# Two graph layers on eight cores: rows of x, adjacencies, weights and output stored by partition

**Profile.** One profiled execution on the slowest core, in us unless ns is written; L12 is line 12 of the kernel. 1 busy time (PEld: TensorE's weight loads), 2 busy tenths in 40 slices (PEclk: granted clock), 3 DMA queues, 4 the chain that ended last, 5 costly groups with the idle time before them and its releaser, 6 DMA issues.

```text
span 77.8 us, 1237 instructions; the slowest of 8 cores (76.5 to 77.8 us)
## 1 busy us (share of the span) xinstructions
PE 72.1 (93%) x440; PEld 64.5 (83%) x440; DVE 57.1 (73%) x171; ACT 32.3 (42%) x62; POOL 23.8 (31%) x27
## 2 busy tenths in 40 slices
PE   4999399999999999999999999999999999999930
PEld 4998388899787899999978879998888888899920
DVE  0098426997979964999886999498988978974540
ACT  0600338197999727200578886000055050315300
POOL 4026000013598000000579999400600000207300
PEclk9999999999999999999999999999999999999998
DMA  0899988589899995550000000000000000000673
GB/s 7 277 104 300 343 174 70 112 303 279 147 236 304 355 328 190 132 188 20 0 0 0 4 0 0 0 0 0 0 0 8 0 0 0 0 4 0 202 249 88
DMA packets 6102, 8.60 MB, mean 111 GB/s; under 512 B 336, under 2 KB 3536, under 8 KB 6096
## 3 DMA queue, kind: packets, MB, share of 16 engines
q1 hardware_dynamic: 5680, 8.00, 37.1%
q10 hardware_dynamic: 416, 0.52, 2.9%
HBM read 7.48 MB, written 1.05 MB: 110 GB/s over the span
## 4 chain that ended last, share of the span: by engine, by line
PE 84%; DMA 9%; POOL 1%; issue 1%; DVE 1%; POOLq 0%
PE ps L671 79%; DMA wq_sb<-wq_cols 9%; PE ps L678 3%; PE ps L689 1%; DVE x L661 1%; POOL ident L242 0%; PE ps L867 0%; POOL ones L238 0%; PE ps L843 0%; PE ps L839 0%; POOL ident L239 0%; PE ps L835 0%; POOLq L242 0%; POOL neg_half L240 0%; POOLq L967 0%
## 5 line engine op out<-in xcount | busy, mean ns | idle before, releaser
L215 POOL TENSOR_TENSOR rstd<-ve,neg_half 128x4 f32<-128x4 f32 x3 | 3.5, 1176 | 27.3 <-DVE ve L407 27.3
L231 POOL TENSOR_TENSOR adj_in<-adj_in,mask_all 128x512 f32<-128x512 f32 x8 | 10.1, 1302 | 1.0 <-DVE xn L427 1.0
L671 PE MATMUL ps<-vl,Ph 128*128 128x256 f32 x32 | 7.9, 281 | 0.0
L671 PE MATMUL ps<-vh,Ph 128*128 128x258 f32 x32 | 7.9, 282 | 0.0
L848 PE MATMUL ps<-ones 128*128 128x128 f32 x38 | 6.6, 356 | 1.0 <-POOL ones L238 1.0
L848 PEld LDWEIGHTS ps<-ones 128*128 128x128 f32 x38 | 6.4, 269 | 1.0 <-POOL ones L238 1.0
L236 POOL TENSOR_TENSOR x<-sv,x 128x256 f32<-128x256 f32 x4 | 3.0, 745 | 13.6 <-ACT sv L319 13.5
L671 PE MATMUL ps<-hTh,sTh 128*128 128x512 f32 x16 | 6.5, 404 | 0.0
L463 DVE TENSOR_TENSOR ps<-ps,adjT_in 128x512 f32<-128x512 f32 x8 | 5.4, 695 | 1.4 <-ACT ps L293 1.4
L671 PE MATMUL ps<-hTl,sTh 128*128 128x512 f32 x16 | 6.3, 396 | 0.0
L671 PEld LDWEIGHTS ps<-vh,Ph 128*128 128x128 f32 x32 | 6.1, 190 | 0.0
(11 more groups left out here) (149 smaller groups left out, 201.9 us busy)
## 6 DMA issues: line engine op xcount, KB each, us to landing
adjT_in<-adjT SPq DMA_DIRECT2D x2, 1024.0 KB, 15.6
adj_in<-adj SPq DMA_DIRECT2D x2, 1024.0 KB, 17.1
x_in<-x SPq DMA_DIRECT2D x1, 512.0 KB, 6.8
wqkT_sb<-wqkT SPq DMA_DIRECT2D x1, 512.0 KB, 8.7
mask_all<-nodemask SPq DMA_DIRECT2D x2, 256.0 KB, 16.8
out<-x SPq DMA_DIRECT2D x2, 256.0 KB, 2.7
out<-x SPq DMA_DIRECT2D x4, 128.0 KB, 2.1
wq_sb<-wq_cols SPq DMA_DIRECT2D x1, 262.0 KB, 7.2
```

Source lines behind the costliest of these rows:

```text
L215: nc.gpsimd.tensor_tensor(rstd[:], ve[:], neg_half[:], ALU.pow).then_inc(rstd_sem, 1)
L231: nc.gpsimd.tensor_tensor(adj_t, adj_t, mask_all[n.number][:], ALU.mult).then_inc(adjm_ready, 1)
L671: mm = nc.tensor.matmul(out_ap, stationary, moving, start=begins and i == 0, stop=ends and i == len(pairs) - 1)
```

**Timings so far.**

| what | us |
|---|---|
| median of 3 runs | 80.34 |
| lowest and highest | 79.28, 81.38 |
| the profiled execution, its own time | 79.54 |
| its span (first to last instruction, slowest core) | 77.8 |
| spans of the eight cores | 76.5 to 77.8 |
| TensorE busy | 72.1 (93%) |
| VectorE, ScalarE, GpSimd busy | 57.1, 32.3, 23.8 |
| bytes moved by DMA on that core | 8.60 MB in 6102 packets |

**Computes.**

```python
# x (16, 512, 256), adj (16, 512, 512), nodemask (16, 512), all float32
def layer0(x, adj):                       # h in, attention over neighbours
    q, k, v = x @ Wq.T + bq, x @ Wk.T + bk, x @ Wv.T + bv
    w = adj * exp(q @ k.T)
    return (w / sum(w, axis=2)) @ v

def layer1(x, adj, mask):
    q, k = split(x @ Wqk); v = x @ Wv1
    agg = adj @ (k * mask[:, :, None])
    w = mask * sum(q * agg, axis=-1) / sqrt(256)
    return softmax(w, axis=1)[:, :, None] * v

h = maximum(layernorm(x), 0); x = x + layer0(h, adj)
h = maximum(layernorm(x), 0); x = x + layer1(h, adj, mask)
```

**Modification.** Every array whose rows are tiled is read or written with `(p t)` in place of `(t p)`: the four rows (two for `wvT` and `wv1`, four for `wqkT`) that one partition takes lie one behind the other in memory. The host puts the arrays into that order before the launch and turns the output back afterwards. What lies in each tensor on the chip is the same as before, and so is every instruction after the loads. `wq_cols`, `wk`, `bv` and `nodemask` lie as they did.

```diff
-    x_rows = x.rearrange("b (t p) d -> b p t d", p=P)
-    adj_rows = adj.rearrange("b (t p) j -> b p t j", p=P)
-    adjT_rows = adjT.rearrange("b (t p) i -> b p t i", p=P)
-    out_rows = out.rearrange("b (t p) d -> b p t d", p=P)
+    x_rows = x.rearrange("b (p t) d -> b p t d", p=P)
+    adj_rows = adj.rearrange("b (p t) j -> b p t j", p=P)
+    adjT_rows = adjT.rearrange("b (p t) i -> b p t i", p=P)
+    out_rows = out.rearrange("b (p t) d -> b p t d", p=P)
...
-            sp.dma_start(wvT_sb[:], wvT.rearrange("(k p) d -> p k d", p=P)).then_inc(wv_landed, DMA)
+            sp.dma_start(wvT_sb[:], wvT.rearrange("(p k) d -> p k d", p=P)).then_inc(wv_landed, DMA)
             sp.dma_start(x_in[1][:], x_rows[1]).then_inc(x_landed[1][0], DMA)
-            sp.dma_start(wqkT_sb[:], wqkT.rearrange("(k p) d -> p k d", p=P)).then_inc(wqk_landed, DMA)
+            sp.dma_start(wqkT_sb[:], wqkT.rearrange("(p k) d -> p k d", p=P)).then_inc(wqk_landed, DMA)
...
-                    sp.dma_start(wv1_sb[:], wv1.rearrange("(k p) d -> p k d", p=P)).then_inc(wv1_landed, DMA)
+                    sp.dma_start(wv1_sb[:], wv1.rearrange("(p k) d -> p k d", p=P)).then_inc(wv1_landed, DMA)
...
+    def rows_by_partition(a):
+        return np.reshape(np.swapaxes(np.reshape(a, (*a.shape[:-2], -1, P, a.shape[-1])), -3, -2), a.shape)
+    def rows_by_tile(a):
+        return np.reshape(np.swapaxes(np.reshape(a, (*a.shape[:-2], P, -1, a.shape[-1])), -3, -2), a.shape)
```

More of the change, by code:

```diff
@@ L955 @@
     shared = {
-        "wk": np.reshape(by_partition(L0_gnn_Wk_w), (P, -1)), "wvT": np.transpose(L0_gnn_Wv_w), "bv": L0_gnn_Wv_b,
-        "wqkT": np.transpose(L1_gnn_Wqk), "wv1": L1_gnn_Wv,
+        "wk": np.reshape(by_partition(L0_gnn_Wk_w), (P, -1)), "wvT": rows_by_partition(np.transpose(L0_gnn_Wv_w)), "bv": L0_gnn_Wv_b,
+        "wqkT": rows_by_partition(np.transpose(L1_gnn_Wqk)), "wv1": rows_by_partition(L1_gnn_Wv),
     }
@@ L963 @@
         wq_cols = np.concatenate([np.reshape(a, (P, -1)) for a in (wq_bq, bk, mask)], axis=1)
-        own = {"x": x[mine], "adj": adj[mine], "adjT": np.transpose(adj[mine], (0, 2, 1)), "nodemask": nodemask[mine],
+        own = {"x": rows_by_partition(x[mine]), "adj": rows_by_partition(adj[mine]),
+               "adjT": rows_by_partition(np.transpose(adj[mine], (0, 2, 1))), "nodemask": nodemask[mine],
                "wq_cols": wq_cols}
@@ L971 @@
     result = run_bass_kernel_spmd(nc, in_maps, core_ids=list(range(CORES)))
-    return np.concatenate([r["out"] for r in result.results], axis=0)
+    return np.concatenate([rows_by_tile(r["out"]) for r in result.results], axis=0)
```

**Estimate beforehand.** TensorE was taken to bound the kernel, holding 84% of the span in the chain of waits. The only gain counted was 0.4 us at the start: 80.34 - 0.4 = 79.9 us, range 78.5 to 81.4.

**After the run.** The edit saved 0.73% of the run time.

| | before | after |
|---|---|---|
| median of 20 runs, us | 79.34 | 78.74 |
| lowest and highest, us | 79.14, 81.38 | 78.28, 79.40 |
| the profiled execution, us | 79.54 | 79.14 |
| its span, slowest core, us | 77.8 (core 4) | 77.4 (core 2) |
| mean span of its eight cores, us | 77.2 | 76.5 |

The changed kernel takes 0.9927 of the time before, 95% interval 0.9908 to 0.9946: 0.58 us less. Ratios and their intervals compare fast runs alone, so they differ a little from the quotient of the medians. The 20 runs also put the starting point lower than the three that were known ahead: 79.34 us and not 80.34.

A forecast was written before the change was run, and what follows sets the result against it.

The forecast's parts named there:

- TensorE bounds the middle: From 13.0 to 36.0 us TensorE is busy for 23.00 of 23.00 us; cheaper adjacency and second-layer weight transfers remove nothing.
- The early loads win a third of the 1.3 us of idle time, 0.4 us: Before the first real matmul: longer runs free DMA engines shared with wq_cols and wk; at most 1.3 us, put at 0.4.
- The reading from one core: At the start: TensorE idle for 1.3 us until wq_cols lands, 7.24 us after its issue at 1.68 us.
- I count no change in them: At the end: single-tile stores remain runs of 1 KB, now 4 KB apart in memory; no change counted.
- The absolute time: Whole kernel: 80.34 - 0.4 = 79.9 us, 0.5% less.
- The way to slower: Start: second x and wqkT hold engines, wq_cols 1 us later, first transposed adjacency late; 82.1 us; slower by over 2%: 0.10.
- The late adjacency: First transposed adjacency, landing at 21.3 us for use at 22.0, comes 1.5 us later, past 0.7 us slack, adding 0.8.

**Why the prediction was off.**

The forecast was a small gain, 0.4 us, all of it at the start of the kernel. The measured gain is 0.58 us (0.7%, interval 0.5 to 0.9%), and most of it is at the end.

**Main cause.** The change turns the store of two tiles, 256 runs of 1 KB, into 128 runs of 2 KB (a run is a stretch of bytes that lie one behind the other in memory). This store stands directly ahead of the last two one-tile stores, and behind it, in 1 KB runs, they land later. The time from the last VectorE instruction to the end of the span fell from 3.37 to 2.77 us. With 2 KB runs in the two-tile stores alone, and nothing else changed, it was 2.73 us and the kernel took 0.9945 of the time before; with the two-tile store of the last graph left out it was 2.70 us. With the new addresses but runs of 1 KB it was 3.44 us, and nothing was gained (0.9997).

The delay is only in part a queue in front of the DMA engines. Over the eight cores the last store took 2.46 us from issue to landing before and 1.87 after; 0.21 us of the 0.59 went while its packets moved, and 0.32 between its last packet and its landing. The neighbour matters too. With the loads alone changed and the stores still in runs of 1 KB, one core (core 0) finished 1.2 us after its neighbour (core 1) and had an ending of 2.6 us, as short as any with 2 KB. So what was shown is that two-tile stores in runs of 1 KB, on all cores at once, lengthen the ending; whether it is the core's own store or its neighbour's that does it was not separated.

**TensorE bounds the middle: right.** From the first product to the last VectorE instruction it is 65.6 us before and after. Longer runs for adjacencies and wv1 alone, over half of the loaded bytes, gave 1.0001. (In the profiles of other kernels single cores reached 66.5 us.)

**The early loads win a third of the 1.3 us of idle time, 0.4 us: the gain is there, smaller than put in, and its path wasn't shown.** With all loads changed and the output as before the kernel gained 0.28 us (ratio 0.9965, interval 0.9946 to 0.9985), and the adjacencies and second-layer value weights by themselves gained nothing. By difference it belongs to x, wvT and wqkT; which of them, and by which wait, was not separated. The reading from one core hid how loose this term is: `wq_cols` took 5.7 to 7.2 us to land on the eight cores of the one profile before, and TensorE's idle time ahead of its first product was 0 to 1.3 us. On two of these cores `wq_cols` had landed 0.85 and 0.35 us before the first product, which followed the warm-up matmuls without a gap; there an earlier landing wins nothing. The warm-ups ended anywhere from 6.9 to 8.4 us.

**"I count no change in them" for the stores at the end: this step failed.** The prediction looked at the one-tile stores alone, whose runs stay 1 KB, and put their change at nothing. It left out the two-tile store, whose runs do become longer and which was issued 0.6 us before the next one, while landing takes over 2 us, so that the stores are under way together. The description of the change had the same gap: it calls every instruction after the loads unchanged, and the stores do change. The missing term measured 0.45 us (with the output alone changed the kernel took 0.9944 of 79.51 us). The two parts alone add up to 0.45 + 0.28 = 0.73 us; the 0.58 us of both together is within their intervals. That the forecast saving of 0.4 us lies near the measured 0.58 is luck: the term that was counted came out smaller, and the one that carried most of the gain was put at nothing.

**The absolute time.** 79.9 us was 80.34 less 0.4. The base was the median of three runs that spread from 79.28 to 81.38 us; over 20 runs it is 79.34 us. So the figure forecast lies above the kernel before, and that 1.0 us of base is more than any term of the sum. The profiled execution's own 79.54 us was already a hint.

**The way to slower** (long runs hold the engines, `wq_cols` lands 1 us later, the first transposed adjacency comes too late) did not happen: with all loads changed `wq_cols` took 6.1 us in the mean of the cores, against 6.3 before. The late adjacency can happen, though: in the profile with two-tile stores in runs of 512 bytes, whose loads are as before, one core began its first product at 7.8 us, VectorE then waited 1.8 us for the first transposed adjacency, and the stretch to the last VectorE instruction was 66.5 us in place of 65.6.

**A theory of mine that fell on the way.** I first put the gain down to the number of runs queued. Runs of 512 bytes, 512 of them, should then have been worse; the time after the last VectorE instruction was 3.04 us, between that of 1 KB (3.37) and 2 KB (2.73), and the kernel was at least not slower (0.9977, interval 0.9953 to 1.0000). What is shown is that two-tile stores in runs of 1 KB lengthen the ending. Why 1 KB is worse than both its neighbours is open.

The Trainium skill, in "DMA: Bandwidth & Descriptors", section "Anatomy of one DMA — SWDGE (gpsimd) path", says that most of a transfer's fixed time is the wait until the target memory confirms the last byte, and that this can be long when the target is HBM, the chip's main memory. The traces here, of stores that SyncE issued, bear out only part of it. In the kernel after, the last store of 128 KB takes 1.87 us in the mean: 0.81 us until its first packet, 0.57 us of packets, and 0.49 us from the last packet to the landing, so the wait for the landing is less than half of the fixed time. But it is the part that grows: in the kernel before it was 0.81 us in the mean and up to 1.1 us.

**What to carry to other kernels.**

When a kernel ends in several stores, cost them together: with a two-tile store in runs of 1 KB ahead of it the last one took 2.46 us to land, in runs of 2 KB 1.87 us, so the form of the bigger store before it counts as well as its own. Measure the ending as a number of its own, from the last compute instruction to the end of the span, on every core; here its mean over the cores was 3.34 to 3.44 us in four kernels that write runs of 1 KB alone, though single cores lay between 2.6 and 3.6 us, and the spans of one profile scattered by up to 1.6 us. And don't build a forecast of half a per cent on a median of three runs that spread by 2.6%.

**What was unexpected in the hardware.**

The ending isn't monotonic in the length of the stores' runs. With the two-tile stores in runs of 512 bytes, 1 KB and 2 KB the time after the last VectorE instruction was 3.04, 3.37 and 2.73 us. In the last 128 KB of stores, written in packets of 1 KB every time, a packet took 59 to 63 ns in the mean of the cores behind a two-tile store of 1 KB runs (four kernels), and 47 to 48 ns behind one of 512-byte or 2 KB runs (four kernels; a fifth, without that store, had 47).

With stores in runs of 1 KB, a core whose last stores come later than those of its neighbour had a shorter ending. With the loads alone changed, core 0 finished its work at 74.5 us and core 1 at 73.3 us of their own spans; their endings took 2.6 and 3.0 us, those of the other six cores, less than 0.4 us apart from their neighbours, 3.5 to 3.6. In the kernel before, the pairs 2 and 3, 4 and 5 finished over 0.8 us apart, and the later core's ending was 3.1 us, the earlier one's 3.5. The Trainium skill, in "HBM Reference", section "Specifications (TRN2)", says that the two cores of a pair share the bandwidth of their memory. The numbers fit that, but no run here gave one core of a pair less to write, so the cause isn't shown.
